# Vision block kernel: order of the stacked keys, staging of output-projection pieces, start of the first dequantisation, engine of the exponents

### What is the reference?

```python
A = jnp.exp(A_abslog + 1j * A_phase);  dtA = jnp.log(A)
Cc = (C[..., 0] + 1j * C[..., 1]) * (A - 1.0) / dtA
K = jnp.exp(dtA[:, :, None] * t)
h = 2.0 * jnp.einsum('chn,hnl->chl', Cc, K).real
...
xn = layernorm(h)
xq, xk, xv = (xn @ w.T for w in (wq, wk, wv))      # 32 heads of 32
xq, xk = rotary(xq), rotary(xk)
probs = softmax(where(causal, xq . xk * hd ** -0.5, -1e30))
h = h + (probs . xv) @ wo.T
...
xn = layernorm(h)
y = where(norm(xn) > 64, xn @ w8.T, xn @ w4.T) + bias   # w = lut[codes]
h = h + y
```

### Which lines change?

The diff has four parts. The exponents `powers` are multiplied on GpSimd instead of VectorE, the absolute turns are taken by an integer mask, and two sines are issued after the cosines that the first powers need. In the first turn the output-projection pieces 24 to 27 are loaded into the buffers of the stacked heads (`o_stage`) and 28 to 31 into the staging slots, and the first dequantisation and the pieces have other places in the lists of ScalarE and VectorE. In the last turn the stacked keys are issued ahead of the feed-forward weight loads. There, too, the second half of the last value product follows the first scores, with `values_half` moved to match.

```diff
--- before.py
+++ after.py
@@ -159,6 +159,7 @@
         x_t = B(F16, 2, KT, P)
         q_t, k_t = B(F16, 2, KT, P), B(F16, 2, KT, P)
         q3, k3 = B(F16, HEADS, P), B(F16, HEADS, P)
+        o_stage = [b.rearrange("p h t -> p (h t)").bitcast(F32)[:, n * L:(n + 1) * L] for b in (q3, k3) for n in range(2)]
         rot = B(F32, L)
         h_res = rot
         v_bd = B(F16, 2, IMGS, HEADS // 2, 2 * HD)
@@ -210,7 +211,7 @@
             return P_BANKS[(QUADS * g + n) % 4][:, :]
 
         S = {n: sem(n) for n in (
+            "... o_loaded_0 o_loaded_1 o_loaded_2 o_loaded_3 ..."
             "q1_ready q2_ready w_mult wt_mult w_ready mixed h0_copied h0_stored_0 h0_stored_1 w_hi w_lo "
             "h_loaded dq_masked dq_termed dq_sum ln_step var_ready rstd_ready xn_ready xt_pe xt_hi xt_lo "
             "q_pe q_scaled q_rotated qt_pe qt_hi qt_lo q_stacked k_pe k_scaled k_rotated kt_pe kt_hi kt_lo k_stacked "
@@ -264,8 +265,10 @@
             for dst, name in ((ident[:], "c_ident"), (rot_c[:], "c_rot"), (mask[:], "c_mask"), (shifts[:], "c_shifts")):
                 sp.dma_start(dst, a[name]).then_inc(S["const_loaded"], 16)
 
-            def load_piece(m, slot, first=False):
-                if not first:
+            def load_piece(m, slot, first=False, since=None):
+                if since is not None:
+                    sp.wait_ge(S["w_lo"], since - STAGES + slot + 1)
+                elif not first:
                     sp.wait_ge(S["w_lo"], m - STAGES + 1)
                 sp.dma_start(w_stage[:, slot], a["w_t"][m]).then_inc(S[f"w_loaded_{slot}"], 16)
 
@@ -357,13 +360,10 @@
                 sp.wait_ge(S["xt_pe"], 2 * TILES)
                 load_c(0)
                 stack(q_t, q3, (0, 1, 0), t + 1, S["q_stacked"], S["qt_hi"], S["qt_lo"])
-                sp.wait_ge(S["q_pe"], 2 * TILES)
-                for n in range(4):
-                    load_wf(n)
                 stack(k_t, k3, (0, 0, 1), t + 1, S["k_stacked"], S["kt_hi"], S["kt_lo"])
                 sp.wait_ge(S["kt_pe"], 2 * TILES)
                 load_res(t)
-                for n in range(4, JS - 1):
+                for n in range(JS - 1):
                     load_wf(n)
                 sp.wait_ge(S["v_pe"], 2 * TILES)
                 load_c(1)
@@ -390,13 +390,17 @@
             load_pieces(CHUNKS + STAGES, 3 * KT)
             load_words(0)
             load_lut(0)
+            for n in range(4):
+                sp.dma_start(o_stage[n], a["w_t"][3 * KT + n]).then_inc(S[f"o_loaded_{n}"], 16)
             sp.wait_ge(S["xt_pe"], 2)
             load_h(1)
-            load_pieces(3 * KT, 3 * KT + KT // 2)
             sp.wait_ge(S["dq_step"], DQ)
             load_words(1)
+            for slot in range(STAGES):
+                load_piece(3 * KT + STAGES + slot, slot, since=3 * KT)
+            sp.wait_ge(S["w_lo"], 3 * KT + 2)
             stack(q_t, q3, (0, 1, 0), 0, S["q_stacked"], S["qt_hi"], S["qt_lo"])
-            load_pieces(3 * KT + KT // 2, PIECES)
+            sp.wait_ge(S["w_lo"], 3 * KT + 4)
             stack(k_t, k3, (0, 0, 1), 0, S["k_stacked"], S["kt_hi"], S["kt_lo"])
             turn(0, 0, 1)
             with sp.Fori(0, (TILES - 4) // 2) as g:
@@ -546,12 +550,13 @@
                 if not qkv:
 
                     product(G[1], x_t, V, 0, S["v_pe"])
-                    product(G[2], x_t, V, 1, S["v_pe"])
+                    product(G[2], x_t, V, 1, S["v_pe"], FRONT)
                     pe.wait_ge(S["q_stacked"], 16 * 12 * (t + 1))
                     pe.wait_ge(S["k_stacked"], 16 * 12 * (t + 1))
                     pe.wait_ge(S["ot_lo"], 2 * t)
                     score_chunk(0)
                     score_chunk(1)
+                    product(G[2], x_t, V, 1, S["v_pe"], BACK)
                     output(t - 1, 0)
                     weight_transposes(t)
                     prob_transposes(0)
@@ -718,12 +723,12 @@
             sine("ai", both, AC, 1.0)
             sine("p1", im, PC, -1.0)
             sine("p2", re, PC, -1.0)
-            sine("x2", re, XC, -1.0)
-            sine("x2", im, XC, 1.0)
             act.wait_ge(S["turns_ready"], 2)
             cosine("ar", both, AC, 1.0)
             cosine("p1", re, PC, 1.0)
             cosine("p2", im, PC, -1.0)
+            sine("x2", re, XC, -1.0)
+            sine("x2", im, XC, 1.0)
             cosine("x1", both, XC, 1.0)
             cosine("y1", re, YC, 1.0)
             sine("y1", im, YC, 1.0)
@@ -734,10 +739,15 @@
                 act.wait_ge(S[f"w_loaded_{slot}"], 16 * (g + 1))
                 nc.scalar.activation(weights[:, STAGES * g + slot, 0], w_stage[:, slot], ACT.Copy, scale=WS).then_inc(S["w_hi"], 1)
 
-            def pieces_hi(m0, m1):
-                for g in range(m0 // STAGES, m1 // STAGES):
-                    for slot in range(STAGES):
-                        piece_hi(g, slot)
+            def o_piece_hi(n):
+
+                if n < STAGES:
+                    act.wait_ge(S[f"o_loaded_{n}"], 16)
+                    src = o_stage[n]
+                else:
+                    act.wait_ge(S[f"w_loaded_{n - STAGES}"], 16 * (3 * KT // STAGES + 1))
+                    src = w_stage[:, n - STAGES]
+                nc.scalar.activation(weights[:, 3 * KT + n, 0], src, ACT.Copy, scale=WS).then_inc(S["w_hi"], 1)
 
             def four_chunks(g, first=False):
                 for k in range(STAGES):
@@ -864,9 +874,8 @@
                 if not qkv:
 
                     values_half(t, 0, G[1])
-                    dq_terms(12, 14)
+                    dq_terms(12, 16)
                     values_half(t, 1, G[2])
-                    dq_terms(14, 16)
                     exps(0)
                     exps(1)
                     dq_hi(t, JS - 1, True)
@@ -885,33 +894,37 @@
 
                 if not att:
 
+                    dq_terms(0, 1)
+                    piece_hi(5, 2)
                     scale_half(u, 0, G[0], S["q_pe"], S["q_scaled"])
-                    piece_hi(6, 0)
+                    dq_terms(1, 2)
+                    piece_hi(5, 3)
+                    dq_terms(2, 4)
                     scale_half(u, 1, G[1], S["q_pe"], S["q_scaled"])
-                    dq_terms(0, 3)
-                    piece_hi(6, 1)
-                    dq_terms(3, 4)
+                    o_piece_hi(0)
+                    dq_terms(4, 6)
+                    o_piece_hi(1)
+                    o_piece_hi(2)
+                    dq_terms(6, 7)
                     hi8(q_t, M[0], M[1], S["qt_pe"], S["qt_hi"], 2 * u, 1.0)
                     scale_half(u, 0, G[2], S["k_pe"], S["k_scaled"])
-                    dq_terms(4, 6)
-                    piece_hi(6, 2)
-                    dq_terms(6, 8)
-                    piece_hi(6, 3)
-                    dq_terms(8, 9)
+                    dq_terms(7, 9)
                     scale_half(u, 1, G[0], S["k_pe"], S["k_scaled"])
+                    o_piece_hi(3)
                     dq_terms(9, 11)
-                    piece_hi(7, 0)
+                    o_piece_hi(4)
                     dq_terms(11, 12)
+                    values_half(u, 0, G[1])
+                    o_piece_hi(5)
+                    dq_terms(12, 13)
                     hi8(k_t, M[2], M[3], S["kt_pe"], S["kt_hi"], 2 * u, 1.0)
-                    values_half(u, 0, G[1])
-                    piece_hi(7, 1)
-                    dq_terms(12, 13)
-                    piece_hi(7, 2)
-                    dq_terms(13, 15)
+                    dq_terms(13, 14)
+                    o_piece_hi(6)
+                    dq_terms(14, 15)
+                    dq_terms(15, 16)
+                    o_piece_hi(7)
                     values_half(u, 1, G[2])
                     hi8(x_t, M[0], M[1], S["xt_pe"], S["xt_hi"], 2, XS)
-                    dq_terms(15, 16)
-                    piece_hi(7, 3)
                     dq_hi(u, j, odd)
                     return
 
@@ -959,10 +972,9 @@
                 dq_hi(u, j, odd)
 
             act.wait_ge(S["const_loaded"], 64)
-            for m in range(2 * KT + 1, 2 * KT + KT // 2):
+            for m in range(2 * KT + 1, 2 * KT + 6):
                 piece_hi(m // STAGES, m % STAGES)
             hi8(x_t, M[2], M[3], S["xt_pe"], S["xt_hi"], 0, XS)
-            pieces_hi(2 * KT + KT // 2, 3 * KT)
             body(-1, False, True, False, 0, 0)
             body(0, True, True, True, 0, 1)
             with act.Fori(0, (TILES - 4) // 2) as g:
@@ -999,8 +1011,6 @@
             ph_k, u_turn = g_t1, g_t2
 
             full = [P, T, JM]
-            V.tensor_tensor(powers, abslog.unsqueeze(2).broadcast_to(full), mults_s.unsqueeze(1).broadcast_to(full),
-                            ALU.mult).then_inc(S["logs_ready"], 1)
             st.link(V.tensor_scalar(ph_k, phase, 1.0 / TWO_PI, MAGIC, ALU.mult, ALU.add))
             st.link(V.tensor_scalar(ph_k, ph_k, MAGIC, None, ALU.subtract))
             st.link(V.scalar_tensor_tensor(phase, ph_k, -TWO_PI, phase, ALU.mult, ALU.add))
@@ -1010,7 +1020,7 @@
```

(45 more changed lines are left out.)

### What did one profiled run look like?

The page is one execution under the profiler, slowest core; times in us unless marked ns, Lnnn a source line. Parts: engine busy times, 40 slices in busy tenths (PEclk is TensorE's granted clock), DMA queues, the critical chain, the costliest instruction groups (busy, mean ns, idle before and its releaser), DMA issues.

```text
span 1138.8 us, 21207 instructions
## 1 busy us (share of the span) xinstructions
PE 1047.7 (92%) x7392; PEld 559.8 (49%) x7392; DVE 850.4 (75%) x1608; ACT 512.7 (45%) x833; POOL 596.6 (52%) x517
## 2 busy tenths in 40 slices
PE   0785959999999999999999999999999967999998
PEld 0574435554545555454545555554555534455453
DVE  8997778676686868677686968677686746876765
ACT  6344555464546355463536455464536442222221
POOL 0553456474646547474746547474646542645441
PEclk9998879999999999999999999999999987999999
DMA  3577351423233142414224242423234182432211
GB/s 99 189 248 280 119 128 33 93 69 85 45 101 69 43 74 87 96 28 117 44 68 74 71 76 55 99 54 84 46 100 75 40 251 117 167 135 88 108 41 74
DMA packets 145436, 110.13 MB, mean 97 GB/s; under 512 B 112496, under 2 KB 131056, under 8 KB 145392
## 3 DMA queue, kind: packets, MB, share of 16 engines
q1 hardware_dynamic: 145392, 109.56, 35.2%
HBM read 51.85 MB, written 31.59 MB: 73 GB/s over the span
## 4 chain that ended last, share of the span: by engine, by line
PE 43%; DVE 22%; POOL 15%; issue 13%; ACT 4%; DMA 1%; SPq 1%; POOLq 0%; DVEq 0%; ACTq 0%
PE bank L457 24%; PE bank L679 13%; POOL s_work L1508 8%; POOL s_work L1517 4%; PE bank L448 4%; DVE s_work L1240 3%; DVE s_work L1084 3%; POOL s_work L1512 2%; DVE s_work L1209 2%; DVE s_weights L1068 2%; ACT s_work L816 2%; DVE s_work L1216 1%; DVE s_work L1089 1%; DVE s_work L1212 1%; ACT s_work L835 1%
## 5 line engine op out<-in xcount | busy, mean ns | idle before, releaser
L457 PE MATMUL bank<-s_weights,s_work 128*128 128x512 f16 x3072 | 696.5, 382 | 1.8 <-DVE s_work L1097 1.5
L457 PEld LDWEIGHTS bank<-s_weights,s_work 128*128 128x128 f16 x3072 | 294.6, 98 | 338.4 <-issue 9.2
L1508 POOL TENSOR_TENSOR s_work<-s_work 128x512 f32<-128x512 f32 x240 | 315.9, 1316 | 98.3 <-ACT s_work L835 86.3
L835 ACT ACTIVATE s_work<-s_work 128x512 f32<-128x512 uint16 x256 | 178.5, 716 | 121.8 <-POOL s_work L1508 71.6
L679 PE MATMUL bank<-s_weights 128*128 128x512 f16 x672 | 147.5, 379 | 0.0
L809 ACT ACTIVATE s_work<-s_work 128x512 f32<-128x512 f32 x64 | 40.4, 630 | 170.9 <-POOL s_work L1512 170.9
L1512 POOL TENSOR_TENSOR s_work<-s_work 128x512 f32<-128x512 f32 x64 | 67.3, 1051 | 69.8 <-DVE s_work L1212 69.8
L679 PEld LDWEIGHTS bank<-s_weights 128*128 128x128 f16 x672 | 65.7, 98 | 76.2
L1128 DVE SCALAR_TENSOR_TENSOR s_work<-bank,s_work 64x512 f16<-64x512 f32 x64 | 44.1, 688 | 78.7 <-ACT s_work L780 78.2
L1240 DVE TENSOR_SCALAR s_work<-s_work 128x512 uint16<-128x512 uint16 x256 | 98.3, 444 | 2.0 <-ACT s_work L835 2.0
L1517 POOL TENSOR_TENSOR s_work<-s_work 128x512 f32<-128x512 f32 x64 | 67.4, 1053 | 40.0 <-DVE s_work L1224 40.0
(11 more groups left out here) (115 smaller groups left out, 1193.4 us busy)
## 6 DMA issues: line engine op xcount, KB each, us to landing
s_work<-h_scratch SPq DMA_DIRECT2D x48, 512.0 KB, 4.0
s_work<-s_work SPq DMA_DIRECT2D x384, 64.0 KB, 2.2
s_work<-in_w_t SPq DMA_DIRECT2D x32, 512.0 KB, 5.0
h_scratch<-s_work SPq DMA_DIRECT2D x32, 512.0 KB, 2.7
out_h<-s_work SPq DMA_DIRECT2D x16, 512.0 KB, 2.6
wf_scratch<-s_work SPq DMA_DIRECT2D x7, 896.0 KB, 6.0
s_weights<-wf_scratch SPq DMA_DIRECT2D x7, 896.0 KB, 7.5
s_work<-in_c_t SPq DMA_DIRECT2D x16, 128.0 KB, 2.6
```

What stands on the lines that cost most here:

```text
L457: last = nc.tensor.matmul(bank[:, :], x[:, xp, k], w(k, wp, half), start=(k == 0 and n == 0), stop=(k == KT - 1 and n == 2))
L835: nc.scalar.activation(dq_term[:, v % 2] if v else dq_w, dq_mask[:, v % 4], ACT.Copy, scale=dq_lut[:, v:v + 1]).then_inc(S["dq_termed"], 1)
L1508: Gp.tensor_tensor(dq_w, dq_w, dq_term[:, v % 2], ALU.add).then_inc(S["dq_sum"], 1)
```

### How long did it take before?

| what | value |
|---|---|
| median time | 1136.84 us (1134.58 to 1138.22) |
| profiled execution | 1140.59 us, span 1138.8 us |
| TensorE matmul busy | 1047.7 us (92%) |
| VectorE busy | 850.4 us (75%) |
| GpSimd busy | 596.6 us (52%) |
| ScalarE busy | 512.7 us (45%) |
| mean granted TensorE clock | 0.976 |
| GpSimd L1512, 128x512 f32 | 1051 ns each |
| GpSimd L1477, 128x512 f32 | 1390 ns each |
| ScalarE L735, one piece, 128x1024 | 1.04 us |

### What was predicted before the run?

VectorE was taken to bound the opening and TensorE the kernel from about 118 us. Terms 3.5 + 7 + 4 = 14.5 us, less 1 us, gave 13.5 us: 1123.5 us predicted, range 1116 to 1131.

### What happened to the run time?

Change in run time: -0.87%.

The changed kernel took 1126.01 us (median of four runs, 1124.65 to 1128.45) against 1137.22 us before: 11.2 us less by medians, a ratio of 0.9913 with a 95% interval of 0.9890 to 0.9935. Its profiled execution took 1128.45 us, with a span of 1126.7 us; that of before 1140.59 and 1138.8. The profiled execution of before is 2.4 us longer than the longest of its four runs here, and that of after is the longest of its four. The two spans differ by 12.1 us, and the traces say where.

What follows compares the result with a forecast made beforehand.

Steps and rivals of the forecast that it cites:

- the opening: Start of the kernel, VectorE the chain: exponents go to GpSimd, first sines wait for it; 3.5 us kept of roughly 6.
- the first turn: TensorE's 9.3 us wait for the first dequantisation's sums: masks start earlier, about 3 us remain; 7 us gained.
- the last turn: TensorE's 8.2 us wait for stacked keys: issued first, they land near 928 instead of 934.6 us; about 4 us kept.
- 1 us of possible loss: First tiles of the last stage queue behind seven weight loads, which may return 1 us.
- way to no gain: Second tile's input queues behind four added pieces, VectorE stops; with late last-stage tiles some 17 us, for 1140 us.

### Why was the prediction right in the sum and wrong in its terms?

The forecast of 1123.5 us, in a range of 1116 to 1131, held the measured 1126.0 us. But it added 3.5 us for the opening, 7 us for the first turn and 4 us for the last, less 1 us of possible loss, and the traces show 0.1, 1.2 and 4.5 us there, and 6.2 us in the mixer, which it did not mention. That the sum came out was luck: without those 6.2 us the kernel would have taken some 1132 us, an estimate from the two traces, just past the range's end of 1131.

**The main cause of the measured gain** is the order in which VectorE and GpSimd take turns in the mixer: 6.2 of the 12.1 us between the two profiled executions. In the kernel before, four slow chunks (one of 4.88 us and three of 5.67) stand among chunks of 4.00 us. They arise when GpSimd's multiply starts just ahead of VectorE's low weight piece (45.61 against 45.76 us): the piece then takes 2.09 us instead of 1.22 and the next addition 1.49 instead of 0.69. With the opening's change alone (exponents on GpSimd, mask, later sines) the mixer went from 74.59 to 68.39 us and the kernel from 1137.2 to 1130.5 us. With VectorE held up by 0.4 us in one chunk of the changed kernel the slow chunks came back, and the mixer took 73.13 us. In all four traces of kernels with the exponents on VectorE the mixer took 71.2 to 74.6 us; in the three with them on GpSimd and VectorE not held up 68.4 to 69.1. So the gain hangs on an order that the change happens to set; by which way the engine of the exponents sets it stays open. Those four traces show four, three, two and three slow chunks with the same mixer code. Each kernel has one trace, so how the number varies between executions of one kernel is not shown.

The three parts do not add up. Alone on the kernel before, the opening's change gained 6.6 us by medians, the first turn's 1.6 and the last turn's 6.8, together 15.0, and all of them 11.2. In the traces the full kernel is behind in the last turn by 3.1 us, and in the first turn by 1.6 us, against the kernels with that part alone.

**The opening (forecast 3.5 us, measured 0.1).** The step that failed is that GpSimd would multiply the exponents while VectorE went on. VectorE's first operation, on 64 elements, took 4.25 us and ended with GpSimd's 4.24 us multiply, where VectorE had multiplied the exponents itself in 2.63 us: the same work in series, on a slower engine. With the multiply put back on VectorE, and all else left changed, the first mixer product came 1.3 us earlier than in the changed kernel, at 27.53 us. What the mask (1.40 us instead of 2.63) and the later sines free is thus spent on the move. The prediction also misread a row: it counted the 2.64 us at 11.13 us as the absolute turns, but that is the subtraction of the whole turns, which the change leaves. The timeline of the kernel before has the absolute turns in L1013, beside ScalarE's five sines:

```profile
13.79 3.39 ACT L708 ACTIVATE s_work<-s_work 128x64 f32<-128x64 f32 x5 [4.09 <-DVE s_work L1011]
13.79 2.63 DVE L1013 SCALAR_TENSOR_TENSOR s_work<-s_work 128x2368 f32<-128x2368 f32 x1
```

They ended at 16.4 us and the sines at 17.2, so by these rows the mask alone could take nothing off the chain. The cosines also end later: the last cosine of the table, which VectorE needs, ended at 26.2 us in the changed kernel (24.4 before), and VectorE stood 0.2 us for it. The Trainium skill, on the page "SBUF — State Buffer", section "Who interferes with whom", says that VectorE and GpSimd share a pair of ports under an exclusive lock and names `tensor_scalar` among the operations that can take it; it also says that a VectorE instruction with two inputs in SBUF contends with a GpSimd instruction that reads SBUF. The trace agrees in both places, with 4.25 us for the 64 elements of a `tensor_scalar` here and 2.09 us for the weight piece in the mixer, which has two buffers as inputs.

**The first turn (forecast 7 us, measured 1.2 between the two profiled executions).** Its length varies between traces: 52.4 to 55.1 us in three kernels with the old first turn, 51.6 to 53.9 in four with the new one, so the 1.2 us are not clear of that spread. By medians the change to the first turn alone gained 1.6 us (0.3 to 3.1). The masks did start earlier, by 4.6 us relative to the first query product where 6 to 8 were forecast, and the wait for the sums did halve, from 9.3 to 4.8 us. The step that failed is that nothing else would take the place of that wait. The prediction itself named the queue as its way to no gain: the second tile's input stands behind the added pieces, VectorE stops 4.2 us for it, the rotations come late, and TensorE waits 3.8 us for the rotated queries. With that input loaded ahead of the four pieces the first turn took 48.22 us instead of 53.88, and the kernel 1120.24 us. So the order of two loads withheld 5.7 us. Without it the gain is 6.9 us against the profiled execution of before, as forecast, but 4.2 to 4.4 us against the two other traces with the old first turn.

**The last turn (forecast 4 us, less 1 us for late tiles; measured 4.5).** Right in mechanism, and near in size. The stacked keys no longer share the queue with four weight loads, and the wait for them fell from 8.2 to 4.1 us. The loss behind the seven weight loads did not come: the feed-forward stage takes 161.3 us in every trace. What the forecast left out is the clock: after 4.1 us of standing, TensorE works at a granted clock of 0.73 for the next 11.6 us, part of them at the lower of its two levels, 1.2 and 2.4 GHz. The kernel before worked at 0.74 behind its 8.2 us, so this loss is one that the change could have saved and did not. With the last turn's change alone the wait was 1.8 us and the granted clock behind it 1.00 (0.86 in the 9.2 us ahead of it), and the same stretch gained about 7 us.

### What carries over to other kernels?

Before a term is added for a GpSimd operation beside VectorE, look in the trace for a pair of theirs that already overlaps: where a short operation has two durations, the two engines take turns, and the move may save nothing; here it cost 1.3 us. Where two engines meet once per iteration with a margin of 0.15 us, an edit upstream can turn the order, so cut the result by stretches and look at those the diff does not touch before crediting those it does. When loads are added to a queue, check what was next in it and who waits for that.

### What did the runs show of the hardware?

- A VectorE operation on 64 elements took 4.25 us beside a GpSimd multiply and 0.19 us without one. In the mixer, VectorE's operations with two buffers as inputs stretch (1.22 to 2.09 us, 0.69 to 1.49 us), while its products of a buffer and a bank (L1084 before, L1100 after) take 1.21 us in either order.
- The order sustains itself: once GpSimd is first, it is first again in the next chunk, for two to four chunks in five traces. The first costs 0.88 us and each further one 1.67 us.
- One thing stays open. In all four kernels with the exponents on VectorE, VectorE stands 0.47 or 0.48 us ahead of its addition in the fourth chunk, of which the profile names no cause, and 0.18 us in the four with it on GpSimd. The added work of 0.4 us in the same place of the changed kernel put GpSimd first, so the 0.3 us more of standing are likely what does it in the others; that is argued, not shown. Whether it comes from the list of instructions being one longer, or from something else, was not tried.
- GpSimd multiplied 2,368 elements in 4.24 us; the estimate from its operations on 512 was 5 to 6 us.
- What the clock costs behind a stand was not fixed: behind 4.1 us, TensorE's 36 matmuls took 10.53 us in the changed kernel and 9.01 us in the one with the second tile's input loaded first, against 7.94 us at full clock.
